# Moving the quantised tile inside VectorE's program, with filler matmuls and later weight requests at the start

**Profile.** One profiled execution on the slowest core, in us unless ns is written; L12 is line 12 of the kernel. 1 busy time (PEld: TensorE's weight loads), 2 busy tenths in 40 slices (PEclk: granted clock), 3 DMA queues, 4 the chain that ended last, 5 costly groups with the idle time before them and its releaser, 6 DMA issues.

```text
span 1252.4 us, 18549 instructions; the slowest of 8 cores (1244.7 to 1252.4 us)
## 1 busy us (share of the span) xinstructions
PE 1188.0 (95%) x6276; PEld 571.1 (46%) x6276; DVE 581.1 (46%) x857; ACT 285.8 (23%) x810; POOL 351.4 (28%) x358
## 2 busy tenths in 40 slices
PE   2899999999999999899999998888899999999998
PEld 2444444444445555444444444444444444444443
DVE  5468311222446665543434127777732217984221
ACT  4655300000026665200000034444400000000000
POOL 0010012322232332111111024444433334443333
PEclk9999999999999999999999999999999999999999
DMA  9499656567977776999888644444344479643442
GB/s 258 100 223 245 104 102 123 114 125 163 191 176 171 176 176 129 206 205 185 193 191 190 149 76 102 102 93 102 102 128 163 148 149 242 138 130 123 143 160 76
DMA packets 64123, 190.15 MB, mean 152 GB/s; under 512 B 7584, under 2 KB 7712, under 8 KB 61984
## 3 DMA queue, kind: packets, MB, share of 16 engines
q0 software_dynamic: 18432, 67.12, 33.4%
q1 hardware_dynamic: 45600, 121.85, 31.8%
HBM read 230.85 MB, written 25.20 MB: 204 GB/s over the span
## 4 chain that ended last, share of the span: by engine, by line
PE 79%; DVE 7%; DMA 4%; ACT 4%; issue 4%; DVEq 0%; SPq 0%; POOL 0%; ACTq 0%; POOLq 0%
PE mm L428 77%; ACT G L807 4%; DMA KV<-x 3%; DVE G L651 3%; DVE nmax L623 2%; DVE G L654 1%; DMA G<-xr 1%; PE tr L469 1%; PE sc L453 1%; DMA G<-wf 1%; PE tr L472 1%; PE av L482 1%; POOL G L893 0%; SPq L268 0%; DVE R L656 0%
## 5 line engine op out<-in xcount | busy, mean ns | idle before, releaser
L428 PE MATMUL mm<-R,W 128*128 128x512 bf16 x5120 | 1123.1, 380 | 4.4 <-DVE R L656 2.3
L428 PEld LDWEIGHTS mm<-R,W 128*128 128x128 bf16 x5120 | 498.3, 98 | 596.3 <-issue 12.8
L615 DVE CAST KV<-mm 128x512 bf16<-128x512 f32 x64 | 44.3, 692 | 257.9 <-PE mm L428 257.9
L668 DVE SCALAR_TENSOR_TENSOR G<-mm,wsc,S 128x512 f32<-128x512 f32 x64 | 48.0, 751 | 170.4 <-PE mm L428 170.4
L787 ACT ACTIVATE KV<-mm 128x512 bf16<-128x512 f32 x64 | 38.2, 597 | 384.3 <-PE mm L428 384.3
L807 ACT ACTIVATE G<-sc,nmax 128x128 bf16<-128x128 f32 x256 | 90.4, 365 | 147.8 <-DVE nmax L623 138.1
L899 POOL TENSOR_TENSOR KV<-KV,G 128x512 f32<-128x512 f32 x60 | 75.8, 1264 | 120.1 <-DVE G L668 119.7
L879 POOL TENSOR_TENSOR G<-G,rsum 128x512 bf16<-128x512 bf16 x64 | 67.5, 1054 | 136.9 <-DVE rsum L632 133.9
L893 POOL TENSOR_TENSOR G<-KV,BA 128x512 f32<-128x512 f32 x60 | 76.6, 1276 | 103.5 <-DVE R L656 89.4
L651 DVE TENSOR_TENSOR G<-G,BB 128x512 f32<-128x512 f32 x64 | 78.0, 1219 | 0.0
L865 POOL DMA_DIRECT2D W<-wv x32 | 24.3, 759 | 170.9 <-PE mm L428 163.3
(11 more groups left out here) (63 smaller groups left out, 600.9 us busy)
## 6 DMA issues: line engine op xcount, KB each, us to landing
G<-wf SPq DMA_DIRECT2D x37, 512.0 KB, 6.6
KV<-x SPq DMA_DIRECT2D x16, 1024.0 KB, 12.3
W<-wq POOLq DMA_DIRECT2D x32, 512.0 KB, 9.5
W<-wk POOLq DMA_DIRECT2D x32, 512.0 KB, 6.8
W<-wv POOLq DMA_DIRECT2D x32, 512.0 KB, 6.7
W<-wo POOLq DMA_DIRECT2D x32, 512.0 KB, 5.3
W<-wfq SPq DMA_DIRECT2D x32, 512.0 KB, 3.6
KV<-xr SPq DMA_DIRECT2D x60, 256.0 KB, 4.0
```

Source lines behind the costliest of these rows:

```text
L428: m = e.matmul(mm[n % 4][:], W[u % NW][:, c * 128:(c + 1) * 128], mov, start=(c == 0), stop=(c == KC - 1))
L615: e.tensor_copy(qk_out(h, stg_, ob, t), bank_view(n, stg_)).then_inc(v_ev, 1)
L668: e.scalar_tensor_tensor(tb[s % 2], mm[n % 4][:], wsc[:, 0:1], S[:, (s % 2) * 512:(s % 2 + 1) * 512], ALU.mult, ALU.mult).then_inc(v_ev, 1)
```

**Starting point.**

| quantity | value |
|---|---|
| time, median of 3 runs | 1254.2 us (1253.59 to 1254.25) |
| the profiled execution's own time | 1253.93 us |
| its span on the slowest core | 1252.4 us |
| spans of the 8 cores | 1244.7 to 1252.4 us |
| TensorE busy | 1188.0 us (95%) |
| VectorE busy | 581.1 us (46%) |
| ScalarE busy | 285.8 us (23%) |
| GpSimd busy | 351.4 us (28%) |

**Computes.**

```python
xn = _layernorm(x, axis=-1)
# attention: within one token, over its 16 heads
q, k, v = xn @ wq.T, xn @ wk.T, xn @ wv.T          # (b, s, 16, 128)
q, k = apply_rope(q), apply_rope(k)                # same angle for all heads of a token
scores = einsum('bshd,bstd->bsht', q, k) / sqrt(128)
attn = einsum('bsht,bstd->bshd', softmax(scores), v) @ wo.T
# feed-forward with a ternary weight and activations rounded to 255 levels
w_scale = max(mean(abs(weight)), 1e-6)
w_quant = clip(round(weight / w_scale), -1, 1)
a_scale = max(abs(xn), axis=-1)
x_quant = clip(round(xn * (127 / a_scale)), -127, 127)
ffn = einsum('bsi,oi->bso', x_quant, w_quant) * (w_scale * a_scale / 127)
out = x + attn + ffn
```

**Modification.** In the stages that hold attention, VectorE's reciprocal for step s+2 moves behind that group's piece of the feed-forward weight and, in the O stage, behind the three operations of the quantised tile s-1; the addition to the O result s-1 now comes after them, in both halves. At the start, TensorE runs 8, 6, 6 and 4 matmuls of 128x512 behind the first four turned token blocks, into a PSUM bank that the fourth group later overwrites; their moving operand, the mask, is loaded earlier. The third, fourth and fifth weight blocks are requested after token blocks 5, 7 and 7, where they followed 4, 5 and 6 (counted from 0).

```diff
--- before.py
+++ after.py
@@ -334,9 +334,9 @@
 
         x_load(0)
         e.dma_start(out=ident[:], in_=ident_in).then_inc(d_ident, 16)
+        e.dma_start(out=maskn[:], in_=mask_in).then_inc(d_mask, 16)
         for a in range(1, 8):
             x_load(a)
-        e.dma_start(out=maskn[:], in_=mask_in).then_inc(d_mask, 16)
         for a in range(8, 16):
             x_load(a)
 
@@ -487,8 +487,12 @@
 
         e.wait_ge(d_ident, 16)
         e.wait_ge(g_init, 2)
+        e.wait_ge(d_mask, 16)
         for a in range(4):
             turn_tokens(a)
+
+            for i in range((8, 6, 6, 4)[a]):
+                e.matmul(mm[3][:], ident[:], maskn[:], start=True, stop=True)
         for n, (h, stg_, ob, t) in enumerate(GROUPS):
             if 1 <= n <= 4:
                 turn_tokens(n + 3)
@@ -715,27 +719,28 @@
                 if s + 2 < NBATCH:
                     row_max(ah, s + 2)
                 turned(ah, s)
-                if s + 2 < NBATCH:
-                    row_scale(ah, s + 2)
             if n in PIECES_AT:
                 if PIECES_AT[n] < 32:
                     abs_sum(PIECES_AT[n])
                 else:
                     quant_weight(PIECES_AT[n])
+            if stg_ == SO and 2 * ob + t >= 1:
+
+                quantise_tile(h, 2 * ob + t - 1)
+            if (h, stg_) in ATT_STAGE and s + 2 < NBATCH:
+                row_scale(ah, s + 2)
             if stg_ in (SQ, SK, SV):
                 if not ON_ACT[n] and n not in (1, 3):
                     evict(n)
                 if stg_ == SV and ob == NOB - 1:
                     row_scale(h, t)
             elif stg_ == SO:
-
                 s = 2 * ob + t
                 if s >= 1:
                     o_out(h, s - 1)
-                    quantise_tile(h, s - 1)
                 if s == NBATCH - 1:
+                    quantise_tile(h, s)
                     o_out(h, s)
-                    quantise_tile(h, s)
             else:
                 ffn_out(h, 2 * ob + t)
 
@@ -901,7 +906,7 @@
         e.memset(epsc[:], EPS).then_inc(g_init, 1)
         e.memset(ones, 1.0).then_inc(g_init, 1)
         for u in range(NW):
-            e.wait_ge(d_x[(1, 3, 4, 5, 6)[u]], 16)
+            e.wait_ge(d_x[(1, 3, 5, 7, 7)[u]], 16)
             w_load(u)
         for n, (h, stg_, ob, t) in enumerate(GROUPS):
             if n in XN_AT:
```

**Predicted.** The prediction took TensorE to bound the kernel, with VectorE's program setting the pace in the first half's O stage. It summed 15 + 2.3 - 2 + 4, about 19 us, to 1235 us, with 1223 to 1245 eight times in ten.

**Outcome.** Change in run time: -3.0%.

The changed kernel took 1218.03 us, the median of four runs (1217.65 to 1218.33), against 1254.22 us for the kernel before beside it, 36.2 us less. The ratio on record is 0.9703, with a 95% interval of 0.9691 to 0.9716; the two medians give 0.9711, inside it. The forecast was 1235 us, 1223 to 1245.
These are the busy times of the changed kernel, from the page; the span is that of its slowest core.

A forecast was written before the change was run, and what follows sets the result against it.

The forecast's parts named there:

- the mechanism: First half's O stage: the quantised tile moves into VectorE's 1.28 us idle wait for the exponentials, shortening TensorE's eviction waits.
- 15 us in the first half's O stage: First half's O stage: about 0.5 us of TensorE's 0.92 us wait regained in each of 29 steps.
- 2.3 at its end: End of first half's O stage: last quantised tile no longer waits for last O group, removing one 2.3 us wait.
- 4 at the start: Start: later weight requests land last token blocks sooner, filler keeps TensorE's clock up; 4 us gained.
- 2 in the second half's O stage: Start of second half's O stage: first addition stands behind a quantised tile while TensorE needs its bank; 2 us lost.
- 0.5 us of gain in each of 29 steps: First half's O stage: a ring of about 4.95 us replaces the 5.45 us step, returning about 0.5 us each.
- the 2.35: Term of the O-stage ring: 2.35 us from the quantised tile's first operation to GpSimd's release.
- the ring: First half's O stage: reciprocal, GpSimd's scaling, its centring, quantised tile, next reciprocal; about 4.95 us a step.
- The slower outcome that the prediction feared: O-stage ring: GpSimd's operations stretch to 1.6 us each, ring passes 5.8 us, kernel 1264 us; slower given 0.02.
- 4.5 us left: First half's O stage: TensorE's own work per step, 5.45 less the 0.92 us wait, taken as 4.5 us.
- The wait for the seventh block: Start: TensorE's 2.71 us wait for the seventh token block mostly goes, within the start's 4 us.

**Why the prediction was right and wrong.**

The direction and the mechanism held; the size did not. The prediction added 15 us in the first half's O stage, 2.3 at its end and 4 at the start, less 2 in the second half's O stage, about 19 us; 36.2 us were measured.

**The main cause.** In the first half's O stage VectorE made its quantised tile behind a reciprocal that waits for ScalarE's exponentials, and VectorE's own order of work set the step: 5.45 us, of which 1.28 us were idle. With the tile ahead of the reciprocal TensorE runs without a wait at 4.35 us a step, and the stage fell from 171.2 to 138.4 us. That move alone, made in this stage and nowhere else, brought the kernel to 0.9743 of its time (0.9725 to 0.9761), 32.2 us.

**The step that failed: 0.5 us of gain in each of 29 steps.** The prediction saw that a ring would close (reciprocal, GpSimd's scaling, its centring, the quantised tile, the next reciprocal) and sized it at about 4.95 us (its terms add to 4.98), from durations of the old order. In the changed kernel it took 4.36. The scaling and the centring were sized well: 2.63 us to the centring's end against 2.68 measured to the tile's start. The tile was not: 2.35 us stood in the sum, and 1.68 us passed from its first operation to the reciprocal. Two things were wrong in the 2.35. It was read to the moment when GpSimd wakes, while VectorE's own next instruction starts 0.23 us sooner, at 877.97 and not 878.20 us in the step of before:

```profile
877.97 0.69 DVE L623 TENSOR_REDUCE nmax<-sc 128x4 f32<-128x512 f32 x1
878.20 1.27 POOL L893 TENSOR_TENSOR G<-KV,BA 128x512 f32<-128x512 f32 x1 [1.76 <-DVE R L656]
```

And it held a first operation of 1.13 us, which had started while GpSimd's scaling was running: the scaling ended at 876.44 us (875.40 and 1.04) and the operation at 876.98 (875.85 and 1.13), 0.54 us later. Alone it takes 0.69 us, and in the new order it starts as GpSimd's centring ends. The run that put a GpSimd operation of 1.03 us back beside it shows that this is what the ring hangs on: the operation went to 1.45 us, the step to 5.10 and the kernel to 0.9866 of the time before (0.9847 to 0.9886), about 20 us slower than the changed kernel. The slower outcome that the prediction feared, GpSimd's two operations stretched to 1.6 us each, did not come: in the step of the changed kernel they kept 1.04 and 1.27 us.

The Trainium skill states on the page "SBUF — State Buffer", in the section "Who interferes with whom", that a VectorE instruction with two inputs in SBUF contends with a GpSimd instruction that reads SBUF; its section "Summary: rules for kernel authors" adds that the second one to issue is fully blocked until the first finishes. The traces agree for an operation that begins while one of GpSimd's is running: it ended 0.54 to 0.56 us after GpSimd's in all 440 such cases on the eight cores of the kernel before and all 159 of the changed kernel, wherever it began. "Who interferes with whom" also says that an instruction with one SBUF input does not contend outside its two-port modes; the trace agrees: the addition to the O result takes its other input from PSUM, and in the changed kernel GpSimd's scaling began 0.23 us into it and kept its 1.04 us.

**TensorE's own step was read too long.** The prediction took the 0.92 us of the wait from the 5.45 us and had 4.5 us left; the step without a wait is 4.35. That shortfall did not enter the sum, which went by the ring, but it is why even the whole of the shown waits would not have been enough. Four matmuls of 128 columns span 0.39 us in the trace, and the next four start 0.22 us after them, so a wait costs more than the idle time that is shown. In the step of before:

```profile
874.21 0.39 PE L472 MATMUL tr<-ident_s,KV 128*128 128x128 bf16 x4
...
875.54 0.38 PE L482 MATMUL av<-G 128*128 128x128 bf16 x4 [0.94 <-ACT R L816]
```

Between the last transposes and the product with V, start to start, that step has 1.33 us, where one without a wait has 0.22 (821.57 to 821.79 us in the changed kernel): each wait cost 1.11 us. Two of the 29 waits stood in the Q stage; 27 times 1.11 is 30.0 us. The handover to F, below, cost 2.5 us by the same measure (2.70 us start to start for 0.22). Together that is 32.5 of the stage's 32.7 us.

**A term that was missing: the Q stage.** There the reciprocal moved behind the pieces of the feed-forward weight, which the prediction passed over. On the median core the stage went from 151.2 to 147.8 us, on the slowest cores of the two traces from 154.5 to 148.6. On that slowest core of before, and on no other, the granted clock was 0.57 from 514 to 518 us, behind a wait of 2.2 us at the stage's end: the wait and the group of 16 matmuls after it, 5.30 us for 3.62, are why the stage was longer there than on the median core. With the O stage changed alone, this stage kept its 151.9 us.

**The handover to F: right, but worth more.** The last tile no longer stands behind the addition to the last O group; the wait of 2.3 us was forecast to go and went. Behind that wait the granted clock was 0.50 (1.2 GHz) from 915 to 917 us on the slowest core before, and 1.00 from 873 to 877 us in the changed kernel. The first half's F stage took 112.0 us on that core, 110.7 on the five cores of before whose clock stayed up there, and 110.3 in the changed kernel, which the prediction did not count.

**The second half's O stage: right in kind, too small.** The first addition now stands behind a tile and TensorE waits for its bank. The prediction gave it 2 us. These are the rows of the changed kernel's timeline:

```profile
997.34 2.48 POOL L898 TENSOR_TENSOR G<-G,BA 128x512 f32<-128x512 f32 x2 [10.76 <-DMA G<-xr]
998.83 1.53 DVE L655 TENSOR_TENSOR G<-G,BB 128x512 f32<-128x512 f32 x1 [14.18 <-POOL G L898]
...
1001.35 0.68 DVE L680 TENSOR_TENSOR G<-mm,G 128x512 f32<-128x512 f32 x1
...
1002.18 14.08 PE L428 MATMUL mm<-R,W 128*128 128x512 bf16 x53 [4.63 <-DVE G L680]
```

The tile takes 2.52 us there (998.83 to 1001.35), since GpSimd centres its second tile beside it and the first operation is blocked again, 1.53 us long. TensorE waited 4.63 us, where it had waited 0.80 before, and behind the longer wait its clock was low, as the stretches after the two waits show (stretch; busy us and instructions of TensorE, its weight loads, VectorE, ScalarE and GpSimd; granted clock, DMA share, GB/s; the kernel before first):

```profile
1040.00:1044.00 4.00, 3.73 (x18) 1.76 (x19) 3.79 (x6) 0.00 (x0) 2.33 (x3) 1.00 1.02 252
...
1002.00:1006.00 4.00, 3.82 (x10) 1.34 (x11) 3.79 (x6) 0.00 (x0) 2.24 (x3) 0.50 0.93 152
```

At the lower of its two clocks, 1.2 GHz, TensorE started twelve matmuls 0.43 us apart instead of 0.22, about 2.5 us. The wait's 3.8 and these 2.5 are the 6.3 us by which this O stage grew on the slowest cores, from 111.5 to 117.8 us, against the 2 that the prediction gave. The shorter F stage ahead of it gave 1.7 of them back, so the stretch from F to the end grew by 4.6 us there, and by about 4 between the run with the O stage of the first half alone and the run with the whole of VectorE's order. How much of the wait beyond the tile's 2.52 us is due to the residual, which GpSimd waits for, arriving later against TensorE, was not separated.

**The start: the size about right, in part by luck.** Forecast at 4 us; alone it gave a ratio of 0.9973 (0.9955 to 0.9991), 3.4 us. The wait for the seventh block, 2.71 us on the slowest core before, went, as forecast. The first group of 16 matmuls took 5.34 us on the slowest core before and 3.61 with the filler ahead of it, on all eight cores of the changed kernel: before, its matmuls started 0.43 us apart up to 33 us and about 0.21 from there. The granted clock reads 1.00 there in both kernels, so its rows do not show what the filler changed. Much of that runs into the next wait: the transposes of the fifth token block then wait 1.90 us for ScalarE, where they had waited for nothing. And the late weight requests bring waits of their own: two for weight blocks, 1.9 us together. The prediction had neither of these losses.

The range failed with the sum: it ended at 1223 us, which is what the sum comes to if all of the 26.7 us of waits came back, and the stage gave more than its waits showed.

**What to carry to other kernels.**

When a step is reordered, size the new ring with each operation's time in its new neighbourhood: a VectorE operation with two inputs in SBUF that was read beside a running GpSimd operation is too long, here 1.13 us for 0.69. Price a wait of TensorE by the starts of its matmuls with and without the wait, not by the idle time in the waits view, which here showed 0.94 us where 1.11 were lost, and look at the granted clock behind a long wait: behind the one of 4.63 us it was 0.50, and that cost another 2.5 us. And when an instruction is moved in a helper that several stages share, give each of these stages a term of the sum.

**What the runs showed of the hardware.**

The 128x512 f32 product of two SBUF tiles on VectorE took 0.69 us with no GpSimd tensor operation beside it and 1.13, 1.45 and 1.53 us when it began during one; in each of these cases it ended 0.54 to 0.56 us after that operation, so its length was set by where in the other one it began. GpSimd's scaling kept its 1.04 us when it began during the addition with one input in PSUM. GpSimd can be the one that is held up: in the second half's O stage of the kernel before, a centring that began 0.03 us into the product took 1.77 us for 1.27, and the product kept 0.68. The starts alone do not always tell who is held up: in the same stage a product that began 0.36 us ahead of the centring, while GpSimd was issuing a DMA, took 2.20 us, and the centring 1.28.

```profile
1103.14 0.57 POOL L865 DMA_DIRECT2D W<-wo  x1 [1.96 <-PE mm L428]
1103.37 2.20 DVE L651 TENSOR_TENSOR G<-G,BB 128x512 f32<-128x512 f32 x1
1103.73 1.28 POOL L893 TENSOR_TENSOR G<-KV,BA 128x512 f32<-128x512 f32 x1
...
1113.73 0.68 DVE L651 TENSOR_TENSOR G<-G,BB 128x512 f32<-128x512 f32 x1
1113.76 1.77 POOL L893 TENSOR_TENSOR G<-KV,BA 128x512 f32<-128x512 f32 x1 [2.69 <-DMA KV<-xr]
```
